# Second attention of a two-layer kernel: scores on the 64 rows of a head, query stacks copied whole

## The edit

From group 2 on for the maxima (`T1`) and from group 1 on for the scores (`T2`), a query stack is copied with one activation over 128 rows into slot 0 of its tile. The matmuls then take rows 64h to 64h+63 of both operands for head h, instead of 128 rows of which half are zeros. Of `qTb` only the half that group 0 uses is cleared. Transposes, `pv1`, VectorE's work and the order of all instructions stay.

```diff
--- before.py
+++ after.py
@@ -496,6 +496,7 @@
 
         Q_CHUNKS = [(p, h, t, kc) for p in range(2) for t, kc in ((1, 0), (1, 1), (0, 0)) for h in (1, 0)]
         NQC = len(Q_CHUNKS)
+        WHOLE = {"T1": 2, "T2": 1}
         NQU = NG1 * NQC
         Q_AHEAD = NQC + 8
         Q_FROM = (0, 2, 4, 7, 9, NQC)
@@ -787,8 +788,8 @@
 
             for t in range(4):
                 k_stack_lo(t)
-            for q in (qTa, qTb):
-                pool.memset(q[:].bitcast(F), 0.0)
+            pool.memset(qTa[:].bitcast(F), 0.0)
+            pool.memset(qTb[:, 0:WHOLE["T2"], :, :].bitcast(F), 0.0)
             pool.drain()
             q_stack_lo(0)
             for t in range(4, NT):
@@ -1115,8 +1116,9 @@
                 if m == 0:
                     pe.wait_ge(s["ffn_lin"], OT)
                 need(pe, "qm_max", m - len(Q_FIRST) + 1 if m < Q_WIDE + NQM else m - NQM + 1)
-                pe.matmul(psum[:, q_bank(m), :], qTa[:, g % 2, h, p * OWN + t * P:p * OWN + (t + 1) * P],
-                          kT1[:, g % 3, 512 * kc:512 * kc + 512], start=True, stop=True).then_inc(s["qm_psum"], 1)
+                rows, at = (slice(None), h) if g < WHOLE["T1"] else (slice(HS * h, HS * h + HS), 0)
+                pe.matmul(psum[:, q_bank(m), :], qTa[rows, g % 2, at, p * OWN + t * P:p * OWN + (t + 1) * P],
+                          kT1[rows, g % 3, 512 * kc:512 * kc + 512], start=True, stop=True).then_inc(s["qm_psum"], 1)
 
             def k_scores(n):
 
@@ -1126,8 +1128,9 @@
                 need(pe, "km_exp", n - NKM + 1)
                 for i, at in STEPS[u]:
                     for h in range(2):
-                        heads = qTb[:, g % 2, h, :].rearrange("r (p n) -> r p n", p=2)
-                        last = pe.matmul(psum[:, KM + 2 * (n % NKM) + h, at:at + 2 * own_from(i)], kT1[:, g % 3, i * P:(i + 1) * P],
+                        rows, q = (slice(None), h) if g < WHOLE["T2"] else (slice(HS * h, HS * h + HS), 0)
+                        heads = qTb[rows, g % 2, q, :].rearrange("r (p n) -> r p n", p=2)
+                        last = pe.matmul(psum[:, KM + 2 * (n % NKM) + h, at:at + 2 * own_from(i)], kT1[rows, g % 3, i * P:(i + 1) * P],
                                          heads[:, :, OB * i:], start=True, stop=True)
                 last.then_inc(s["km_psum"], 1)
 
@@ -1425,7 +1428,9 @@
                 what, g, half = x
                 n = T_OF[x]
                 act.wait_ge(s["t_psum"], n + 1)
-                if what in ("T1", "T2"):
+                if what in ("T1", "T2") and g >= WHOLE[what]:
+                    last = act.activation((qTa if what == "T1" else qTb)[:, g % 2, 0, :], psum[:, t_bank(n), 0:512], ACT.Copy)
+                elif what in ("T1", "T2"):
                     for h in range(2):
                         rows = slice(HS * h, HS * h + HS)
                         last = act.activation((qTa if what == "T1" else qTb)[rows, g % 2, h, :], psum[rows, t_bank(n), 0:512], ACT.Copy)
```

## What the kernel has to compute

```python
x = L0_attn_hidden_states                       # 2 x 1024 x 512, float32
xn = _layernorm(x)
s = _L0_attn_ref(xn, ...)    # 32 heads of 128, 8 key heads, band |i-j| < 128 excluded
g = _silu(_L0_ffn_ref(xn, ...))
x = x + s * g
xn = _layernorm(x)
s = _L1_attn_ref(xn, ...)    # the second attention
g = _silu(_L1_ffn_ref(xn, ...))
x = x + s * g

def _L1_attn_ref(x, Wq, Wk, Wv, Wo):            # 32 heads of 16, 8 key heads
    q, k, v = x @ Wq, x @ Wk, x @ Wv            # reshaped to heads; q and k get rope
    scores = einsum('bhqd,bhkd->bhqk', q, k_h) / sqrt(16)
    scores = where(causal, finfo.min, scores)
    attn = softmax(scores)
    ctx = einsum('bhqk,bhkd->bhqd', attn, v_h)
    return ctx @ Wo
```

## Where the time went without the edit

| what | value |
|---|---|
| timed runs, median | 1463.13 us |
| the profiled execution's own time | 1466.08 us |
| its span on the slowest core (core 5) | 1464.3 us |
| spans of all cores | 1456.8 to 1464.3 us |
| TensorE busy | 1411.9 us (96%) |
| ScalarE busy | 1051.7 us (72%) |
| VectorE busy | 992.4 us (68%) |
| GpSimd busy | 562.5 us (38%) |

### Profiler output for the unedited kernel

How to read it: one execution, slowest core, us unless ns; L and a number is a source line. 1 busy time by engine, 2 the same in 40 slices (tenths; PEclk the granted TensorE clock), 3 DMA queues, 4 the chain that set the end, 5 groups by cost and what they waited for, 6 DMA issues and landing times.

```text
span 1464.3 us, 25114 instructions; the slowest of 8 cores (1456.8 to 1464.3 us)
## 1 busy us (share of the span) xinstructions
PE 1411.9 (96%) x9376; PEld 1240.5 (85%) x9376; DVE 992.4 (68%) x1984; ACT 1051.7 (72%) x1839; POOL 562.5 (38%) x473
## 2 busy tenths in 40 slices
PE   4989999999999999999999999999999999999997
PEld 3658998999899998999999989898998999887554
DVE  5875667666756667666666667676566777877885
ACT  2556777877767877887677778777677778764664
POOL 2744442444325422543344325433353332644000
PEclk9999999999999999999999999999999999999899
DMA  8232110111102100210011002101111014101000
GB/s 272 57 104 76 38 36 15 50 39 37 30 15 59 44 15 23 58 44 23 23 51 44 23 16 58 44 23 30 37 51 30 18 33 140 57 1 52 2 1 15
DMA packets 34907, 65.31 MB, mean 45 GB/s; under 512 B 5346, under 2 KB 5988, under 8 KB 34404
## 3 DMA queue, kind: packets, MB, share of 16 engines
q1 hardware_dynamic: 34208, 62.99, 15.3%
q10 hardware_dynamic: 580, 0.72, 0.2%
HBM read 38.52 MB, written 3.67 MB: 29 GB/s over the span
## 4 chain that ended last, share of the span: by engine, by line
PE 84%; issue 7%; DVE 5%; ACT 2%; DMA 1%; DVEq 0%; POOLq 0%; POOL 0%; SPq 0%; ACTq 0%
PE psum L358 25%; PE psum L360 24%; PE psum L359 24%; PE psum L959 9%; DMA w_st<-in_wk 1%; DVE stat L1650 1%; ACT pT_hi L1337 0%; PE psum L1155 0%; DVE pT_lo L1665 0%; ACT probs L1322 0%; PE psum L924 0%; DVE xn L1629 0%; DVE xT_lo L1500 0%; DVE kT_lo L1510 0%; PE psum L887 0%
## 5 line engine op out<-in xcount | busy, mean ns | idle before, releaser
L1665 DVE TENSOR_TENSOR pT_lo<-psum,pT_hi 128x512 fp32r<-128x512 f32 (+1 forms) x512 | 295.9, 620 | 216.2 <-ACT pT_hi L1337 207.5
L1329 ACT ACTIVATE probs<-probs,stat 128x896 f32<-128x896 f32 x256 | 268.4, 1049 | 106.8 <-DVE stat L1657 106.3
L1322 ACT ACTIVATE probs<-psum,stat 128x896 f32<-128x896 f32 x256 | 259.8, 1015 | 46.4 <-DVE stat L1650 46.4
L1650 DVE TENSOR_REDUCE stat<-psum 128x1 f32<-128x896 f32 x256 | 279.4, 1091 | 8.8
L1337 ACT ACTIVATE pT_hi<-psum 128x512 fp32r<-128x512 f32 (+1 forms) x512 | 250.2, 544 | 15.1 <-PE psum L959 12.6
L358 PE MATMUL psum<-pT_hi,v_lo 128*128 128x256 f32 x896 | 250.8, 280 | 4.9 <-issue 4.9
L360 PE MATMUL psum<-pT_hi,v_hi 128*128 128x256 f32 x896 | 251.1, 280 | 0.0
L359 PE MATMUL psum<-pT_lo,v_hi 128*128 128x256 f32 x896 | 250.0, 279 | 0.0
L681 POOL TENSOR_TENSOR qT_lo<-q_f,qT_hi 128x512 fp32r<-128x512 f32 x64 | 82.7, 1293 | 412.7 <-ACT qT_hi L1248 412.7
L358 PE MATMUL psum<-kT_hi,qT_lo 128*128 128x512 f32 (+1 forms) x512 | 204.4, 399 | 0.3 <-ACT probs L1322 0.3
L360 PE MATMUL psum<-kT_hi,qT_hi 128*128 128x512 f32 (+1 forms) x512 | 187.6, 366 | 0.0
(11 more groups left out here) (226 smaller groups left out, 2744.5 us busy)
## 6 DMA issues: line engine op xcount, KB each, us to landing
swp<-raw SPq DMA_DIRECT2D x160, 128.0 KB, 2.3
w_st<-in_wq SPq DMA_DIRECT2D x32, 256.0 KB, 2.6
w_st<-in_wo SPq DMA_DIRECT2D x32, 256.0 KB, 2.7
xn<-in_x SPq DMA_DIRECT2D x2, 1024.0 KB, 12.0
w_st<-in_wk SPq DMA_DIRECT2D x8, 256.0 KB, 2.7
pr_x<-in_x SPq DMA_DIRECT2D x1, 2048.0 KB, 22.4
w_st<-in_wv SPq DMA_DIRECT2D x8, 256.0 KB, 2.6
g_scratch<-xn SPq DMA_DIRECT2D x1, 2048.0 KB, 8.2
```

Of the source, the lines that this page charges most:

```text
L1322: act.activation(probs[:, t % 3, :], psum[:, 2 * (t % 2):2 * (t % 2) + 2, :] .rearrange("p a n -> p (a n)")[:, 0:KEYS], ACT.Exp, bias=stat ...
L1329: act.activation(probs[:, t % 3, :], probs[:, t % 3, :], ACT.Copy, scale=stat[:, 2, t % 4:t % 4 + 1])\
L1650: dve.tensor_reduce(stat[:, 0, t % 4:t % 4 + 1], psum[:, 2 * (t % 2):2 * (t % 2) + 2, :] .rearrange("p a n -> p (a n)")[:, 0:KEYS], AX.X, ...
L1665: dve.tensor_tensor(pT_lo[dst], psum[:, TA + k, 0:n * P].rearrange("p (k n) -> p k n", k=n), pT_hi[dst].bitcast(F), ALU.subtract).then_inc ...
```

## Timing with the edit

Slower: a run takes 1.1% more time than it did.

The changed kernel takes 1481.91 us, the median of 5 runs, against 1464.47 us before; the ratio is 1.0109, with a 95% interval of 1.0091 to 1.0127. It is slower by about 16 us (the ratio times the time before), and the predicted range of 1455 to 1471 us doesn't hold it. The single times are 1478.92, 1480.04, 1481.91, 1610.29 and 1622.22 us.

The account below looks back on a forecast made before the run. TensorE's in-order queue was taken to set the pace; per group -0.4 - 0.9 - 0.6 + 1.9 = 0, then -0.2 us for changes during waits, times 6.5 groups, -1.3 us: 1461.5 us, range 1455 to 1471.

Parts of the forecast that it names:

- the strongest way to the slower side: In the last groups, the emptier array loses its clock or halves don't overlap: 1.5 us per group more, 1473 us; slower 0.34.
- One copy instead of two: Per group, one 0.60 us copy replaces the second stack's 1.20 us pair, freeing key transpose and exponential: 0.4 us saved.
- Two heads side by side: Two heads' matmuls may run in halves of the array: key scores could save 0.9 us, maxima perhaps 0.6 us, per group.
- Changes of array shape: Transposes at 128 rows amid 64-row scores add 9 or 10 changes a group, 0.2 us lost each: 1.9 us.
- half of the changes may fall where the engine waits anyway: Half of the shape changes fall where TensorE waits anyway at some places, so the group's sum becomes -0.2 us.
- Clearing half of a stack: The halved clearing, 1.82 us before, gives 0.3 us at best.

## Afterwards

### Why the prediction was wrong

**The main cause.** On cores whose groups run slow, TensorE's granted clock falls from 1.00 to 0.50 in the second attention, that is from 2.4 to 1.2 GHz, once the matmuls of the maxima take 64 rows. A group of one key head then takes 17.1 to 17.5 us instead of 12.3 to 12.4. On the slowest core the groups' intervals add up to 101.2 us instead of 83.2 us, nearly all of the 18.9 us by which its span grew. What costs the clock is the half height of the maxima's matmuls; the changes of array shape that come with it don't do so by themselves.

The clock was lost in these runs: with 64 rows for the maxima alone, every core lost it (groups of up to 20.0 us). With both heads on the same 64 rows, so that nothing overlaps and the columns stream as long as before, every core lost it too, and the kernel took 1515.87 us.

It was kept in these: with 64 rows for the scores alone every core kept it (1460.55 us), so half height on those fewer columns (4,608 of 10,752 a group) wasn't enough. With all matmuls at 128 rows and the stacks copied in one piece it held (1460 us). With about 12 more changes of array shape a group at 128 rows it held (1472.61 us). And with throwaway matmuls of 128 rows added to the changed kernel it held again but for a short fall to 0.86 on three cores, and the times fell from 1478.92-1481.91 us to 1473.87-1477.30 us. Not shown is what the maxima on 64 rows would do without their changes of shape.

The Trainium skill, "TensorE: Matmul & The Clock Gate", Part 1, says that "the default state is throttled, and activity releases the throttle"; the rows agree in the two levels, 0.50 and 1.00. TensorE's busy time in the profile didn't foretell which level was granted: with both heads on the same rows it was 11.82 of 12 us in the stretch before the clock fell, and in the kernel before it was 11.06 us where the clock stayed at 1.00.

**The step that failed.** The prediction named a lost clock as the strongest way to the slower side, but left it out of the sum, put it at 1.5 us a group and gave slower 0.34. No row was given for the 1.5 us. The evidence it named for the loss was a stretch of the kernel before in which at first maxima alone ran, at 0.62. Core 5 before:

```profile
1350.00:1360.00 10.00, 8.17 (x20) 3.55 (x19) 9.85 (x29) 2.01 (x4) 0.65 (x3) 0.75 0.11 45
```

In this part, mostly maxima, VectorE was busy for 9.85 of 10 us and TensorE for 8.17 at a clock of 0.75, so a slow clock can cost little there. In the steady groups TensorE is busy for 11 of 12 us, and at half the clock a group grows by 4.7 to 5.1 us, three times the 1.5 us. The time it gave for that way, 1473 us, was 9 us too low, although no core was at the low clock in all groups.

**One copy instead of two: right.** Expected was 0.4 us a group. The copy of the second stack took 0.60 instead of 1.20 us, and with the copies alone changed a group took 11.5 and 11.9 instead of 12.0 and 12.4 us: 0.5 us, and a kernel of 1460 us (whose scores are sums over two heads).

**Two heads side by side: the mechanism was right, the size too large.** Expected were 1.5 us a group (0.9 for scores, 0.6 for maxima). A pair of 512 columns took 0.50 us instead of the 0.74 us that it takes on 128 rows. The third interval between the groups' maxima, on core 0 at full clock in all four kernels, gives the parts: 12.0 us before, 11.5 us with the copies alone, 12.4 us with both heads on the same rows, 11.6 us with the change. So overlap gives 12.4 - 11.6 = 0.8 us.
**Changes of array shape: the mechanism was right, the size twice too large.** Expected were 1.9 us a group for 9 or 10 of them; 12.4 - 11.5 = 0.9 us was measured, and 1.2 to 1.5 us for about 12 of them with their small matmuls. So a change costs about 0.1 us of a group's time, not 0.2. The prediction did say that half of the changes may fall where the engine waits anyway, which would have halved the term, but took only 0.2 us off for it; whether that is the reason isn't shown. Overlap and changes of shape thus cancel (-0.8 and +0.9 us), and at full clock the change is worth the copies, 0.4 us. That the sum came near this, with 0.2 us, is luck: both terms were about twice too large, with opposite signs.

**Clearing half of a stack: as expected, nothing to see.** The clearing of `qTb` took 0.96 instead of 1.82 us, ahead of the groups. Expected was 0.3 us at best; the first maxima of a group came at 1349.6 to 1356.7 us on the eight cores before and at 1350.1 to 1353.5 us after, a spread in which 0.3 us can't be seen.

### What to carry to other kernels

Before cutting a matmul to half the array's height because the other half is zeros, reckon with the clock, and try each part of the change alone: a single matmul of 512 columns took about as long on 128 rows (0.47 us) as on 64 (0.50 us), and with the maxima on 128 rows the clock was kept. After such a change read the granted clock stretch by stretch and core by core, at the stage's own scale, since TensorE's busy share rises when the clock is lost. Here, the gain was to be had with 64 rows for the scores and 128 for the maxima (1460.55 us against 1464.98 us before). The copies alone gave as much (1460 us), but not as a kernel to use, since matmuls over 128 rows of a stack copied whole add up two heads.

### What was not expected of the hardware

- With the scores alone on 64 rows the clock stayed at 1.00, with the maxima alone it fell to 0.50. Why the scores can be carried and the maxima can't stays open; the maxima are the larger share, 6,144 of 10,752 columns a group.
- Cores with the same program lose the clock at different groups and for different lengths: in one execution core 0 kept it for three intervals between groups and ended at 1462.5 us, core 3 for two and ended at 1478.2 us. The slowest of eight sets the time.
- The clock comes back before the groups end: on core 3 the last interval takes 10.6 us after 17.1 us, and the stretch from 1450 us on shows 1.00. What brings it back was not tried.
- Adding two unused matmuls ahead of each stack made the kernel faster than the changed one: 1473.87 to 1477.30 us instead of 1478.92 to 1481.91 us.
